# Handing the normalisation of two of four row tiles from ScalarE to VectorE in twelve adapter units

## The chip, the core and the metric

The kernel runs on one core of one Trainium2 chip. The metric is the device time of one execution in microseconds (us). Engines are named as in the profile: PE is TensorE's matmul side and PEld its weight load, DVE is VectorE, ACT is ScalarE, POOL is GpSimd, SP is SyncE, which here issues all DMAs.

## The reference

Input is `x` of 4 sequences, 512 positions, 512 features, in fp32. A first block does attention and two two-layer perceptrons. Then come three adapter layers, each of this form:

```
h = gelu(x @ W_down[e] + b_down[e])          # 512 -> 256, expert e chosen per sequence
y = x + h @ W_up[e] + b_up[e]                # 256 -> 512
y = (y - mean(y)) * rsqrt(var(y) + 1e-5)     # over the 512 features
x = y * gamma[e] + beta[e]
```

The output of the third adapter layer is the result. Three layers times four sequences make twelve units of work. The change touches only the line with the mean and the variance.

## The kernel before

Each engine runs its own list of instructions in order, and semaphores tie the lists together. The first 1050 us or so are the attention and the perceptrons, which the change leaves alone. The rest are the twelve adapter units, numbered u = 0 to 11 (layer u // 4, sequence u % 4). A unit works on four row tiles (i = 0 to 3), each 128 positions by 512 features.

What each engine does for a unit, with the line numbers of the profile:

- PE: `t_down_mm` (24 matmuls, L536, `psum<-yT,wd`), `t_up_mm` (24 matmuls, L536, `psum<-wu,h_hl`) and `t_transpose` (16 transposes of the normalised rows, L743, `psum<-ident,z`).
- ACT: `z_norm` (L998, four tiles, z times rstd plus nmr, in place), `h_gelu` (two gelus L1008 into `hf`, two casts L1013 into `h_hl`), `y_scale` (four L1022 into `yf`, and for u < 8 four casts L1027 into `yT`).
- DVE: `h_lo` (two subtractions L1354, `h_hl<-hf,h_hl`), `z_stats` (four additions L1374 that make z out of PSUM and `res`, four L1380 and four L1386 that take mean and variance), `factors` (L1348, a tiny operation that makes `nmr`, the shift, from mean and rstd), `y_lo` (four subtractions L1399, `yT<-yf,yT`, u < 8), and in units 0 to 3 `y0_rows` (L1343).
- POOL: two tiny operations (L1502, L1504) that make rstd from the variance, then for u < 8 eight operations on the row tiles: for each tile L1511 (`res<-z,bc`, times gamma) and L1513 (`res<-res,bc`, plus beta), which make the residual of the next layer.

The order is written out by hand. In step s, PE does down(s), up(s-1), transposes(s-2); ACT does z_norm(s-2), h_gelu(s), y_scale(s-2); DVE does h_lo(s), z_stats(s-1) with factors(s-1) at its end, y_lo(s-2). So on DVE the list between two `factors` is: y_lo of one unit, h_lo of another, z_stats of a third.

In units 0 to 9 one `factors` serves all four tiles; in units 10 and 11 (`FINE` = 10) it comes in two halves of two tiles. Unit 11 has another split: ACT normalises tiles 0 and 2, DVE tiles 1 and 3 (`norm_tile`, L1359).

The handover of one unit: the last L1386 lets POOL's L1502 start, L1504 follows, that lets DVE's L1348 run, that lets ACT's first L998 run, and that lets POOL's first L1511 run. On the bank side, down(s+1) on PE needs the first `y_scale` of unit s-2 on ACT, which shares a bank with it.

Of the kernel before, what the change touches and what calls it, by code (L numbers as in the profile page):

```python
# [20 lines left out]
DT = V // P  # L21
# [77 lines left out]
def build(nc, wts, xin, bias_in, codes_in, experts_in, up_w, dn_w, wdu_all, pp_all, gb_all,  # L99
          bup_all, out):  # L100
    ctx = ExitStack()
    with ctx:
# [48 lines left out]
        z = [at("z0", 104, [P, DT, V]), at("z1", 136, [P, DT, V])]  # L151
# [22 lines left out]
        rstd = sm[:, 164:172].rearrange("p (i t) -> p i t", i=2)  # L174
        nmr = sm[:, 172:180].rearrange("p (i t) -> p i t", i=2)
# [116 lines left out]
        t_nmr = sem("shift_ready")  # L292
        t_zn = sem("z_normalised")
# [4 lines left out]
        t_znv = sem("z_normalised_by_vector")  # L298
# [29 lines left out]
        def nmr_count(u, i):  # L328

            return u + 1 if u < FINE else FINE + (u - FINE) * 2 + i // 2 + 1  # L330
# [8 lines left out]
        FINE = 10  # L339
# [192 lines left out]
        def _(pe):  # L532
# [53 lines left out]
            for b in range(B - 1):  # L586
                n = b * PER
# [134 lines left out]
            def t_transpose(u, b):  # L722
                for d in range(DT):
                    if u == 11:
                        pe.wait_ge(t_z, 12 * DT)
                    elif u == 10 and d >= 2:
                        pe.wait_ge(t_yf, (u - 1) * DT + d - 1)
                    elif d >= 2:
                        pe.wait_ge(t_hf, (u + 2) * MT + d - 1)
                    elif u:  # L730
                        pe.wait_ge(t_yf, (u - 1) * DT + d + 3)
                    else:
                        pe.wait_ge(t_hf, MT + d + 1)
                    for i in range(DT):
                        if d == 0 and u == 11:

                            if i % 2:
                                pe.wait_ge(t_znv, i // 2 + 1)
                            else:
                                pe.wait_ge(t_zn, 11 * DT + i // 2 + 1)  # L740
                        elif d == 0:
                            pe.wait_ge(t_zn, u * DT + (i + 1))
                        ins = nc.tensor.transpose(tr_bank(u, d)[:, i * P:(i + 1) * P],  # L743
                                                  z[b % 2][:, i, d * P:(d + 1) * P], ident[:, :])
                    ins.then_inc(t_tr, 1)
# [16 lines left out]
        def _(act):  # L762
# [56 lines left out]
            for b in range(B - 1):  # L819
                n = b * PER  # L820
# [119 lines left out]
            for ci in range(NCH):  # L940
                p, l, c = chunk_of(ci)
                for q in range(QC):
                    for pos in range(len(LAYER_STEPS[l])):
                        n = aop_at(ci, q) + pos
# [47 lines left out]
                    act.wait_ge(y0_done, 2 + DT * (b - 2) + d + 1)  # L992
                    nc.scalar.copy(yT[b][:, 0, d, :], res[:, b, d, :]).then_inc(t_y0hi, 1)

            def z_norm(u, tiles=range(DT)):
                for i in tiles:
                    act.wait_ge(t_nmr, nmr_count(u, i))
                    nc.scalar.activation(z[u % 2][:, i, :], z[u % 2][:, i, :], ACT.Identity,  # L998
                                         scale=rstd[:, u % 2, i:i + 1], bias=nmr[:, u % 2, i:i + 1]).then_inc(t_zn, 1)
# [39 lines left out]
                    y_scale(s - 2)  # L1039
            z_norm(10)  # L1040
            y_scale(10)
            z_norm(11, (0, 2))
            y_scale(11, LAST_BY[0])


# [2 lines left out]
        def _(dve):  # L1048
# [296 lines left out]
            def factors(u, k, n):  # L1345

                dve.wait_ge(t_rstd, nmr_count(u, k))
                nc.vector.scalar_tensor_tensor(out=nmr[:, u % 2, k:k + n], in0=mv[:, u % 2, k:k + n, 0], scalar=-1.0,  # L1348
                                               in1=rstd[:, u % 2, k:k + n], op0=ALU.mult, op1=ALU.mult).then_inc(t_nmr, 1)
# [3 lines left out]
                    dve.wait_ge(t_hhi, u * MT + m + 1)  # L1353
                    nc.vector.tensor_tensor(h_hl[u % 2][:, 1, m, :], hf[m][:, :], f(h_hl[u % 2][:, 0, m, :]), ALU.subtract).then_inc(t_hlo, 1)  # L1354

            def norm_tile(i):

                dve.wait_ge(t_nmr, nmr_count(11, i))
                nc.vector.tensor_scalar(z[1][:, i, :], z[1][:, i, :], rstd[:, 1, i:i + 1], nmr[:, 1, i:i + 1],  # L1359
                                        ALU.mult, ALU.add).then_inc(t_znv, 1)  # L1360

            def z_stats(u):

                for i in range(DT + 2):
                    if i < DT:
                        dve.wait_ge(t_up, u * DT + i + 1)
                        if u >= B:
                            dve.wait_ge(t_res, (u - B) * DT + i + 1)
                        if u >= 2:

                            if u < 10:
                                dve.wait_ge(t_rmul, (u - 2) * DT + i + 1)
                            dve.wait_ge(t_tr, (u - 1) * DT)
                        nc.vector.tensor_tensor(z[u % 2][:, i, :], UP[i], res[:, u % B, i, :], ALU.add).then_inc(t_z, 1)  # L1374
                    if 1 <= i < DT + 1:
                        k = i - 1
                        dve.wait_ge(t_z, u * DT + k + 1)
                        if u >= 1:
                            dve.wait_ge(t_mv, (u - 1) * DT + k + 1)
                        nc.vector.bn_stats(stats[:, k, :], z[u % 2][:, k, :]).then_inc(t_bn, 1)  # L1380
                    if i >= 2:
                        k = i - 2
                        dve.wait_ge(t_bn, u * DT + k + 1)
                        if k == 0 and u >= 2:
                            dve.wait_ge(t_nmr, nmr_count(u - 2, DT - 1))
                        nc.vector.bn_aggr(mv[:, u % 2, k, :], stats[:, k, :]).then_inc(t_mv, 1)  # L1386
                    if i == DT and u >= FINE:
                        factors(u, 0, 2)
                if u == 11:
                    norm_tile(1)  # L1390
                if u >= FINE:
                    factors(u, 2, 2)
                else:
                    factors(u, 0, DT)

            def y_lo(u):
                for d in range(DT):
# [13 lines left out]
            for s in range(13):  # L1411
# [7 lines left out]
                    y0_rows(s + 1)  # L1419
                if 2 <= s < 10:  # L1420
                    y_lo(s - 2)
            norm_tile(3)
            out_scale(11)


# [2 lines left out]
        def _(pool):  # L1428
# [66 lines left out]
            for u in range(12):  # L1495
                i2 = u % 2

                for k, n in ((0, DT),) if u < FINE else ((0, 2), (2, 2)):
                    pool.wait_ge(t_mv, u * DT + k + n)
                    if u >= 2:  # L1500
                        pool.wait_ge(t_zn, (u - 2) * DT + k + n)
                    nc.gpsimd.tensor_scalar(ve[:, i2, k:k + n], mv[:, i2, k:k + n, 1], EPS, 1.0, ALU.add, ALU.mult).then_inc(t_ve, 1)  # L1502
                    pool.wait_ge(t_ve, nmr_count(u, k))
                    nc.gpsimd.tensor_tensor(rstd[:, i2, k:k + n], ve[:, i2, k:k + n], mhalf[:, 0:n], ALU.pow).then_inc(t_rstd, 1)  # L1504

                if u >= 8:
                    continue
                pool.wait_ge(t_bc[i2], 32 * (u // 2 + 1))
                for i in range(DT):
                    pool.wait_ge(t_zn, u * DT + i + 1)  # L1510
                    nc.gpsimd.tensor_tensor(res[:, u % B, i, :], z[i2][:, i, :], bc[i2][:, 0, :], ALU.mult).then_inc(t_rmul, 1)  # L1511
                    pool.wait_ge(t_rmul, u * DT + i + 1)
                    nc.gpsimd.tensor_tensor(res[:, u % B, i, :], res[:, u % B, i, :], bc[i2][:, 1, :], ALU.add).then_inc(t_res, 1)  # L1513
# [56 lines left out]
```

## Time and profile before

| | |
|---|---|
| median of 3 runs | 1237.94 us (1237.73 to 1240.56) |
| the profiled execution, its own time | 1236.85 us |
| span of the profiled execution | 1235.1 us |
| busy in the span | PE 1190.1, PEld 973.7, DVE 797.2, ACT 556.5, POOL 354.9 us |
| granted TensorE clock, mean | 0.994 |

The span runs from the first instruction to the last. The profiled execution's own time is 1.75 us above its span. Busy time of an engine is the sum of its instructions; a DVE instruction that is held up after it was dispatched counts as busy for as long as it lasts, so a long instruction may be one that waited. Rows of the timeline begin with start and duration in us; "x4" are four instructions shown as one row; the brackets tell how long the engine sat idle before, and who released it.

### The profile page before, as it was taken

The page shows a single profiled execution, that of the slowest core. Times are in us where ns is not written, and L with a number is a line of the kernel's source. Part 1 is how long each engine was busy: PE and PEld are TensorE (multiplying, and loading weights), DVE is VectorE, ACT ScalarE, POOL GpSimd, SP SyncE. Part 2 cuts the span into 40 slices and gives each one's busy share as a digit, 9 for nine tenths or more (in the row PEclk, how much of TensorE's full clock was granted, in tenths as well). Part 3 has the DMA queues.
Part 4 walks back from the last instruction along what each step waited for, and adds up shares of the span by engine and source line. Part 5 has one row for each costly group of instructions (what it writes and reads, how often), then busy time and mean ns, then how long its engine had stood idle before and what let it go on. Part 6 is the DMA issues. An engine that isn't in the chain of part 4 may idle for free.

```text
span 1235.1 us, 15220 instructions
## 1 busy us (share of the span) xinstructions
PE 1190.1 (96%) x5312; PEld 973.7 (79%) x5312; DVE 797.2 (65%) x1273; ACT 556.5 (45%) x1052; POOL 354.9 (29%) x347
## 2 busy tenths in 40 slices
PE   7999999899999999999998899989999999999897
PEld 5888878788887788888877688868888888788776
DVE  5444386866677746465667866585555555879986
ACT  5334353543544525252533533544343433366666
POOL 1332232510120404031311510122222220488871
PEclk9999999999999999999999999999999999999999
DMA  5755452114321302121541221411111118655544
GB/s 189 260 210 180 160 178 86 52 51 149 118 66 60 103 9 94 33 70 51 207 194 43 97 75 51 171 52 51 52 52 51 52 34 327 233 190 185 175 138 170
DMA packets 51186, 145.82 MB, mean 118 GB/s; under 512 B 6420, under 2 KB 6420, under 8 KB 46886
## 3 DMA queue, kind: packets, MB, share of 16 engines
q1 hardware_dynamic: 51110, 144.84, 33.4%
q8 instruction: 43, 0.70, 0.2%
q14 instruction: 33, 0.27, 0.1%
HBM read 108.11 MB, written 36.71 MB: 117 GB/s over the span
## 4 chain that ended last, share of the span: by engine, by line
PE 69%; DVE 12%; POOL 9%; ACT 4%; issue 3%; DMA 3%; SPq 0%; POOLq 0%; ACTq 0%; DVEq 0%
PE psum L536 69%; POOL res L1511 3%; POOL res L1513 3%; DMA prep<-wdu_dram 2%; DVE ring L1169 2%; DVE g_hl L1207 1%; ACT z L998 1%; POOL prep L1444 1%; POOL sm L1504 1%; DVE w_t L1181 1%; DVE sm L1380 1%; DVE c_op L1252 1%; DVE w_hl L1200 1%; DVE res L1273 1%; DMA wk_raw<-wts_dram 1%
## 5 line engine op out<-in xcount | busy, mean ns | idle before, releaser
L536 PE MATMUL psum<-g_hl,w_hl 128*128 128x512 f32 x1536 | 352.7, 390 | 1.9 <-DVE g L1195 1.7
L536 PE MATMUL psum<-a_op,ring 128*128 128x512 f32 x1344 | 323.7, 394 | 17.5 <-DVE w_t L1181 10.2
L536 PEld LDWEIGHTS psum<-g_hl,w_hl 128*128 128x128 f32 x1536 | 287.7, 188 | 64.2 <-DVE g L1195 4.6
L536 PEld LDWEIGHTS psum<-a_op,ring 128*128 128x128 f32 x1344 | 253.4, 190 | 76.7 <-DVE w_t L1181 12.8
L1455 POOL TENSOR_TENSOR asum<-rawp 128x256 f32<-128x256 f32 x48 | 40.2, 837 | 621.4 <-DVE ring L1169 612.3
L1207 DVE TENSOR_TENSOR g_hl<-g,g_hl 128x512 fp32r<-128x512 f32 x128 | 97.3, 765 | 113.3 <-ACT g_hl L912 111.6
L536 PE MATMUL psum<-c_op,ring 128*128 128x512 f32 x672 | 164.8, 392 | 0.5 <-DVE c_op L1252 0.5
L1169 DVE TENSOR_TENSOR ring<-asum,ring 128x256 fp32r<-128x256 f32 x192 | 107.0, 561 | 69.9 <-ACT ring L872 68.6
L536 PEld LDWEIGHTS psum<-c_op,ring 128*128 128x128 f32 x672 | 126.7, 189 | 28.2 <-DVE c_op L1252 1.9
L872 ACT CAST ring<-asum 128x256 fp32r<-128x256 f32 x192 | 76.1, 402 | 117.4 <-PE psum L536 112.9
L912 ACT CAST g_hl<-g 128x512 fp32r<-128x512 f32 x128 | 78.5, 618 | 101.2 <-PE psum L536 100.6
L889 ACT ACTIVATE g<-g,sm 128x512 f32<-128x512 f32 x96 | 69.6, 725 | 115.9 <-DVE g L1187 55.9
L1169 DVE TENSOR_TENSOR ring<-rawp,ring 128x256 fp32r<-128x256 f32 x144 | 66.2, 460 | 71.3 <-ACT ring L872 70.8
L1444 POOL TENSOR_TENSOR prep<-prep 128x512 f32<-128x512 f32 x36 | 51.6, 1438 | 131.3 <-ACT prep L783 131.3
L1225 DVE TENSOR_TENSOR res<-psum,res 128x512 f32<-128x512 f32 x96 | 65.4, 691 | 23.7 <-PE psum L536 23.7
L872 ACT CAST ring<-rawp 128x256 fp32r<-128x256 f32 x144 | 57.0, 402 | 46.1 <-PE psum L536 46.0
L536 PE MATMUL psum<-yT,wd 128*128 128x512 f32 x288 | 68.6, 394 | 6.3 <-issue 6.3
L536 PEld LDWEIGHTS psum<-yT,wd 128*128 128x128 f32 x288 | 53.1, 188 | 18.2 <-issue 7.5
L536 PE MATMUL psum<-wu,h_hl 128*128 128x512 f32 x288 | 67.4, 390 | 0.0
L536 PEld LDWEIGHTS psum<-wu,h_hl 128*128 128x128 f32 x288 | 54.0, 188 | 11.2
L896 ACT COPY u_t<-psum 128x512 f32<-128x512 f32 x32 | 18.7, 586 | 81.1 <-PE psum L536 81.1
L1200 DVE TENSOR_TENSOR w_hl<-wraw,w_hl 128x512 fp32r<-128x512 f32 x64 | 51.8, 809 | 2.7 <-ACT w_hl L903 1.3
(126 smaller groups left out, 1466.0 us busy)
## 6 DMA issues: line engine op xcount, KB each, us to landing
rawp<-up_w_dram SPq DMA_DIRECT2D x48, 512.0 KB, 3.6
wdu_split<-prep SPq DMA_DIRECT2D x36, 512.0 KB, 2.9
wraw<-dn_w_dram SPq DMA_DIRECT2D x64, 256.0 KB, 3.0
wd<-wdu_split SPq DMA_DIRECT2D x12, 1024.0 KB, 7.7
wu<-wdu_split SPq DMA_DIRECT2D x12, 1024.0 KB, 5.5
prep<-wdu_dram SPq DMA_DIRECT2D x36, 256.0 KB, 3.3
second_pair_operands<-c_op SPq DMA_DIRECT2D x7, 1024.0 KB, 6.9
a_op<-second_pair_operands SPq DMA_DIRECT2D x7, 1024.0 KB, 12.1
```

What stands on the lines that cost most here:

```text
L536: ins = nc.tensor.matmul(ps, lw(el), rw(er), start=first and i == 0, stop=last and i == 2, skip_group_check=skip)
L872: nc.scalar.copy(ring[n % RING][:, 0, :], aop_src(n)).then_inc(aop_hi, 1)
L889: nc.scalar.activation(dst, src, ACT.Gelu, bias=(cb1, mb1)[l][:, t:t + 1]).then_inc(gelu_done, 1)
L912: nc.scalar.copy(g_hl[t % GHL][:, 0, :], g[:, q, 2 * row + seq, :]).then_inc(g_hi_done, 1)
L1169: nc.vector.tensor_tensor(ring[n % RING][:, 1, :], aop_src(n), f(ring[n % RING][:, 0, :]), ALU.subtract).then_inc(aop_lo, 1)
L1200: nc.vector.tensor_tensor(w_hl[t % 2][:, 1, :], wraw[t % 2][:, :], f(w_hl[t % 2][:, 0, :]), ALU.subtract).then_inc(w_lo_done, 1)
L1207: nc.vector.tensor_tensor(g_hl[t % GHL][:, 1, :], g[:, q, 2 * row + seq, :], f(g_hl[t % GHL][:, 0, :]), ALU.subtract).then_inc(g_lo_done, 1)
L1225: nc.vector.tensor_tensor(dst, bank[4 * seq + m], dst, ALU.add).then_inc(d_evac, 1)
L1444: nc.gpsimd.tensor_tensor(prep[i][:, 1, :], prep[i][:, 1, :], prep[i][:, 0, :], ALU.subtract).then_inc(p_lo, 1)
L1455: nc.gpsimd.tensor_tensor(dst[:, 0, :], src[:, 2, :], src[:, 3, :], ALU.add).then_inc(sums_done, 1)
L1511: nc.gpsimd.tensor_tensor(res[:, u % B, i, :], z[i2][:, i, :], bc[i2][:, 0, :], ALU.mult).then_inc(t_rmul, 1)
L1513: nc.gpsimd.tensor_tensor(res[:, u % B, i, :], res[:, u % B, i, :], bc[i2][:, 1, :], ALU.add).then_inc(t_res, 1)
```

## The change

- ACT's `z_norm` does tiles 0 and 2 of every unit, not all four.
- DVE's `norm_tile(u, i)` does tiles 1 and 3 of every unit, right behind the `factors` of that unit. In units 0 to 9 both follow the one `factors`; in units 10 and 11 tile 1 stands ahead of the second half of `factors`, and tile 3 behind it.
- In unit 11 the order on DVE stays what it was: its tile 3 stood behind the loop and now stands at the end of the last `z_stats`.
- PE, and POOL before it writes rstd or reads z, wait for two counters in place of one: `t_zn` (ACT's tiles) and `t_znv` (DVE's).

```diff
-            def z_norm(u, tiles=range(DT)):
-                for i in tiles:
+            def z_norm(u):
+                for i in (0, 2):
                     act.wait_ge(t_nmr, nmr_count(u, i))
...
-            def norm_tile(i):
-
-                dve.wait_ge(t_nmr, nmr_count(11, i))
-                nc.vector.tensor_scalar(z[1][:, i, :], z[1][:, i, :], rstd[:, 1, i:i + 1], nmr[:, 1, i:i + 1],
+            def norm_tile(u, i):
+
+                dve.wait_ge(t_nmr, nmr_count(u, i))
+                nc.vector.tensor_scalar(z[u % 2][:, i, :], z[u % 2][:, i, :], rstd[:, u % 2, i:i + 1], nmr[:, u % 2, i:i + 1],
                                         ALU.mult, ALU.add).then_inc(t_znv, 1)
...
-                if u == 11:
-                    norm_tile(1)
+                if u < FINE:
+                    factors(u, 0, DT)
+                norm_tile(u, 1)
                 if u >= FINE:
                     factors(u, 2, 2)
-                else:
-                    factors(u, 0, DT)
+                norm_tile(u, 3)
...
                     if u >= 2:
-                        pool.wait_ge(t_zn, (u - 2) * DT + k + n)
+                        pool.wait_ge(t_zn, 2 * (u - 2) + (k + n) // 2)
+                        pool.wait_ge(t_znv, 2 * (u - 2) + (k + n) // 2)
...
-                    pool.wait_ge(t_zn, u * DT + i + 1)
+                    pool.wait_ge((t_zn, t_znv)[i % 2], 2 * u + i // 2 + 1)
```

In PE's `t_transpose` the wait of the first column of tiles becomes `pe.wait_ge((t_zn, t_znv)[i % 2], 2 * u + i // 2 + 1)`.

The order on DVE in the middle of the adapters, from one `factors` to the z of the next unit (z_stats of one unit ends with the BN_AGGR row; yf and yT are the unit before it, hf and h_hl a later one; all line numbers from L743 on are six lower in the changed kernel). Before:

```order
L1386 BN_AGGR sm<-sm 128x2 x2
L1348 SCALAR_TENSOR_TENSOR sm<-sm 128x4
L1399 TENSOR_TENSOR yT_114<-yf_120,yT_114 128x512
L1399 TENSOR_TENSOR yT_114<-yf_121,yT_114 128x512
L1399 TENSOR_TENSOR yT_114<-yf_122,yT_114 128x512
L1399 TENSOR_TENSOR yT_114<-yf_123,yT_114 128x512
L1354 TENSOR_TENSOR h_hl_128<-hf_132,h_hl_128 128x512
L1354 TENSOR_TENSOR h_hl_128<-hf_133,h_hl_128 128x512
L1374 TENSOR_TENSOR z_127<-psum,res 128x512 x2
```

The same place in the changed kernel:

```order
L1380 BN_AGGR sm<-sm 128x2 x2
L1342 SCALAR_TENSOR_TENSOR sm<-sm 128x4
L1353 TENSOR_SCALAR z_126<-z_126,sm 128x512 x2
L1393 TENSOR_TENSOR yT_114<-yf_120,yT_114 128x512
L1393 TENSOR_TENSOR yT_114<-yf_121,yT_114 128x512
L1393 TENSOR_TENSOR yT_114<-yf_122,yT_114 128x512
L1393 TENSOR_TENSOR yT_114<-yf_123,yT_114 128x512
L1348 TENSOR_TENSOR h_hl_128<-hf_132,h_hl_128 128x512
L1348 TENSOR_TENSOR h_hl_128<-hf_133,h_hl_128 128x512
L1368 TENSOR_TENSOR z_127<-psum,res 128x512 x2
```

Two instructions on z stand between `factors` and the first y_lo; everything else keeps its place. The order on ACT at the same place, before:

```order
L998 ACTIVATE z_127<-z_127,sm 128x512 x4
L1008 ACTIVATE hf_132<-psum,sm 128x512
L1008 ACTIVATE hf_133<-psum,sm 128x512
L1013 CAST h_hl_129<-hf_132 128x512
L1013 CAST h_hl_129<-hf_133 128x512
L1022 ACTIVATE yf_120<-psum,sm 128x512
```

and in the changed kernel:

```order
L992 ACTIVATE z_127<-z_127,sm 128x512 x2
L1002 ACTIVATE hf_132<-psum,sm 128x512
L1002 ACTIVATE hf_133<-psum,sm 128x512
L1007 CAST h_hl_129<-hf_132 128x512
L1007 CAST h_hl_129<-hf_133 128x512
L1016 ACTIVATE yf_120<-psum,sm 128x512
```

Two of the four instructions on z are gone there, ahead of the gelus and the y_scale. The end of DVE's list for unit 10, changed kernel:

```order
L1342 SCALAR_TENSOR_TENSOR sm<-sm 128x2
L1380 BN_AGGR sm<-sm 128x2
L1353 TENSOR_SCALAR z_126<-z_126,sm 128x512
L1342 SCALAR_TENSOR_TENSOR sm<-sm 128x2
L1353 TENSOR_SCALAR z_126<-z_126,sm 128x512
L1368 TENSOR_TENSOR z_127<-psum,res 128x512 x2
```

The two TENSOR_SCALAR rows are new there; the second stands between the last `factors` of unit 10 and the first z of unit 11.

## Rows read from the trace of the kernel before

**Rows 1.** The chain of waits in one adapter unit: start, us, engine, output, line

```profile
1139.62 1.03 POOL sm L1504
1140.87 0.83 ACT z L998
1141.83 1.38 POOL res L1511
```

**Rows 2.** Busy time by stretch, factors to factors: stretch, length, engines, PEclk, DMA

```profile
1111.21:1125.94 14.73, 14.73 (x75) 12.44 (x74) 13.22 (x20) 9.96 (x16) 13.06 (x10) 1.00 0.68 193
...
1184.79:1199.50 14.71, 13.28 (x66) 10.67 (x65) 13.20 (x19) 9.86 (x16) 13.04 (x10) 1.00 0.42 144
```

**Rows 3.** Timeline of DVE over one period

```profile
1140.67 0.16 DVE L1348 SCALAR_TENSOR_TENSOR sm<-sm 128x4 f32<-128x4 f32 x1 [1.46 <-POOL sm L1504]
1140.75 4.67 DVE L1399 TENSOR_TENSOR yT<-yf,yT 128x512 fp32r<-128x512 f32 x4
...
1145.49 3.32 DVE L1354 TENSOR_TENSOR h_hl<-hf,h_hl 128x512 fp32r<-128x512 f32 x2
...
1148.72 1.28 DVE L1374 TENSOR_TENSOR z<-psum,res 128x512 f32<-128x512 f32 x2
...
1153.63 0.29 DVE L1386 BATCH_NORM_AGGREGATE sm<-sm 128x2 f32<-128x6 f32 x2
```

**Rows 4.** Timeline of POOL over the same period

```profile
1141.83 1.36 POOL L1511 TENSOR_TENSOR res<-z,bc 128x512 f32<-128x512 f32 x1 [1.19 <-ACT z L998]
...
1144.84 1.72 POOL L1511 TENSOR_TENSOR res<-z,bc 128x512 f32<-128x512 f32 x1
...
1152.68 1.30 POOL L1513 TENSOR_TENSOR res<-res,bc 128x512 f32<-128x512 f32 x1
```

**Rows 5.** Timeline of ACT and PE in the same period

```profile
1140.87 2.93 ACT L998 ACTIVATE z<-z,sm 128x512 f32<-128x512 f32 x4 [4.87 <-DVE sm L1348]
...
1146.75 1.60 PE L536 MATMUL psum<-yT,wd 128*128 128x512 f32 x6 [1.10 <-issue]
```

**Rows 6.** Timeline of DVE, third and fourth y_lo of the period alone

```profile
1141.95 1.79 DVE L1399 TENSOR_TENSOR yT<-yf,yT 128x512 fp32r<-128x512 f32 x1
...
1143.67 1.76 DVE L1399 TENSOR_TENSOR yT<-yf,yT 128x512 fp32r<-128x512 f32 x1
```

**Rows 7.** Timeline of DVE, unit 8, where POOL has no row tiles

```profile
1199.50 0.16 DVE L1348 SCALAR_TENSOR_TENSOR sm<-sm 128x4 f32<-128x4 f32 x1 [1.45 <-POOL sm L1504]
1199.58 2.49 DVE L1399 TENSOR_TENSOR yT<-yf,yT 128x512 fp32r<-128x512 f32 x4
1204.32 1.29 DVE L1354 TENSOR_TENSOR h_hl<-hf,h_hl 128x512 fp32r<-128x512 f32 x2 [2.24 <-ACT h_hl L1013]
```

**Rows 8.** Timeline of DVE, end of unit 11: factors and normalisation

```profile
1228.07 0.16 DVE L1348 SCALAR_TENSOR_TENSOR sm<-sm 128x2 f32<-128x2 f32 x1 [0.86 <-POOL sm L1504]
1228.27 0.55 DVE L1359 TENSOR_SCALAR z<-z,sm 128x512 f32<-128x512 f32 x1
```

**Rows 9.** Durations by line, ns min/median/max, first and last start us, forms

```profile
L1273 DVE TENSOR_SCALAR res<-res x8: 416/959/1526, 1054.8 to 1060.5; 128x512 f32<-128x512 f32 x8
...
L1502 POOL TENSOR_SCALAR sm<-sm x14: 191/193/451, 1078.4 to 1226.8; 128x4 f32<-128x4 f32 x10, 128x2 f32<-128x2 f32 x4
```

**Rows 10.** Timeline of DVE and POOL, unit 1: a near tie

```profile
1096.16 2.49 DVE L1399 TENSOR_TENSOR yT<-yf,yT 128x512 fp32r<-128x512 f32 x4
...
1097.93 1.86 POOL L1511 TENSOR_TENSOR res<-z,bc 128x512 f32<-128x512 f32 x1 [4.32 <-ACT z L998]
...
1097.96 0.68 DVE L1399 TENSOR_TENSOR yT<-yf,yT 128x512 fp32r<-128x512 f32 x1
```

**Rows 11.** Timeline of DVE, units 9 and 10

```profile
1212.58 1.29 DVE L1354 TENSOR_TENSOR h_hl<-hf,h_hl 128x512 fp32r<-128x512 f32 x2 [0.27 <-ACT h_hl L1013]
...
1220.64 0.16 DVE L1348 SCALAR_TENSOR_TENSOR sm<-sm 128x2 f32<-128x2 f32 x1 [1.10 <-POOL sm L1504]
1220.75 1.29 DVE L1374 TENSOR_TENSOR z<-psum,res 128x512 f32<-128x512 f32 x2
```

More of the change, by code:

```diff
@@ L734, in t_transpose @@
                     for i in range(DT):
-                        if d == 0 and u == 11:
-                            if i % 2:
-                                pe.wait_ge(t_znv, i // 2 + 1)
-                            else:
-                                pe.wait_ge(t_zn, 11 * DT + i // 2 + 1)
-                        elif d == 0:
-                            pe.wait_ge(t_zn, u * DT + (i + 1))
+                        if d == 0:
+                            pe.wait_ge((t_zn, t_znv)[i % 2], 2 * u + i // 2 + 1)
                         ins = nc.tensor.transpose(tr_bank(u, d)[:, i * P:(i + 1) * P],
@@ L1041, in _ @@
             y_scale(10)
-            z_norm(11, (0, 2))
+            z_norm(11)
             y_scale(11, LAST_BY[0])
@@ L1388, in z_stats @@
                         factors(u, 0, 2)
-                if u == 11:
-                    norm_tile(1)
+                if u < FINE:
+                    factors(u, 0, DT)
+                norm_tile(u, 1)
                 if u >= FINE:
                     factors(u, 2, 2)
-                else:
-                    factors(u, 0, DT)
+                norm_tile(u, 3)
             def y_lo(u):
@@ L1421, in _ @@
                     y_lo(s - 2)
-            norm_tile(3)
             out_scale(11)
```

## The prediction

> **What bounds the kernel now.** The chain of waits comes first, because only it says which engine a change must touch. In an adapter unit in the middle it runs POOL's rstd, ACT's first normalised tile, then POOL's eight operations on row tiles [rows 1], and the same again a unit later. The reader is to see that ACT has one tile in it, the first, and that tiles 1, 2 and 3 aren't there. The windows from `factors` to `factors` give the period: six of them, from 1111.21 to 1199.50, 14.73 to 14.71 us each, with DVE busy 13.2, POOL 13.04, ACT 9.86 of it [rows 2]. So ACT, which is relieved, has about 4.9 us to spare (it sits idle 4.87 for `factors` [rows 5]), and DVE, which is burdened, has next to none: it runs without a gap from `factors` at 1140.67 to the last aggregate, which ends at 1153.92, and then only waits for POOL's rstd [rows 3].
>
> Is DVE as critical as POOL? POOL's last row operation ends at 1152.68 + 1.30 = 1153.98 [rows 4], DVE's last aggregate at 1153.92 [rows 3]. They finish within 0.1 us of each other, and rstd of the next unit needs both. POOL shows as the chain by a hair. Work added to DVE between `factors` and the last aggregate lengthens the period one for one.
>
> Why does DVE take 13.25 us? Its four y_lo take 4.67 and its two h_lo 3.32 [rows 3]; in unit 8, where POOL has no row tiles, the same instructions take 2.49 and 1.29 [rows 7]. So 4.2 us of a period are DVE held up by POOL. The third y_lo alone takes 1.79 and the fourth 1.76 [rows 6], and POOL's operation beside them 1.72 instead of 1.30 [rows 4]. The two engines take turns: one DVE instruction with both inputs in SBUF, one POOL operation, and so on. A step of this alternation is 1143.67 + 1.76 - (1141.95 + 1.79) = 1.69 us of DVE's time [rows 6], against 2.49 / 4 = about 0.61 for one that goes free [rows 7]: each more instruction that gets into the alternation costs DVE 1.08. Now the first two y_lo go free, since POOL's first operation comes only at 1141.83 [rows 4], 1.16 after `factors`; the other two and both h_lo, four in all, are in it.
>
> **The change, part by part.** *Taken from ACT:* 2 of 4 tiles, 2.93 / 4 = 0.73 each, 1.46 per unit [rows 5]. In the middle this buys nothing for the period: ACT's first tile keeps its time, so POOL's first operation does too. It lets the gelus and the y_scale come 1.4 earlier, and so PE's next down, which now waits 1.10 [rows 5]; PE then waits later, for z.
>
> *Given to DVE, by itself:* the last unit shows one: it starts 0.20 after `factors` and takes 0.545 (shown as 0.55) [rows 8]. Neighbours overlap by 0.08 (0.68 of a free y_lo against 0.61 from one to the next), so two take 0.46 each. The first y_lo moves from 0.08 after `factors` to 0.20 + 2 x 0.46 = 1.12: +1.04 us. The two normalisations meet no POOL operation, as they are done before 1.16.
>
> *By collision:* the y_lo now begin when POOL does. The first is dispatched at 1.12, POOL's first operation at 1.16. If the y_lo goes first, POOL starts after it, and y_lo 2 to 4 and both h_lo are in the alternation: five in place of four, +1.08. If POOL goes first, six: +2.16. The nearest row is unit 1, where a y_lo was dispatched 0.03 after POOL's operation and still went first: it took 0.68, POOL 1.86 [rows 10]. In the period above POOL had 0.12 and won [rows 4, 6]. Here the y_lo is ahead by 0.04, so I take +1.08. Bounds: 0 (the count stays four) and 2.16.
>
> That makes 1.04 + 1.08 = **2.12 per period**, 12.7 for the six. POOL has then five held-up operations instead of four, at 0.4 each, and starts 0.6 later, 1.0 in all; it is no longer the last, DVE is, by 1.1.
>
> Here a rule enters. A tensor_scalar of DVE with both ends in SBUF takes 0.42 alone and up to 1.53 beside POOL [rows 9], and POOL's L1502, 0.19 elsewhere, took 0.45 beside a normalisation in unit 11 [rows 9]. The Trainium skill ("SBUF — State Buffer", "Who interferes with whom") says that VectorE and GpSimd share one pair of SBUF ports under an exclusive lock, taken by tensor_scalar in a two-port mode and by instructions with two SBUF inputs, and that whoever issues first blocks the other fully. By that rule the sum is the one above; without it, by plain durations, it would be 1.04 per period, the low rival below.
>
> *Period 1 to 2* differs: four y0_rows stand between `factors` and y_lo, so the y_lo slide 1.04 from 1096.16 to 1097.2 while POOL's first operation comes at 1097.93 [rows 10]. Two y_lo go free, not four; the latter two join the two h_lo in the alternation. DVE's shift is less than 1.04 + 2.16, because POOL's operation, which now waits until 1098.5 for the last y_lo, goes when the second is through: from 1098.4 on four steps of 1.69 end at 1105.1, where the z of unit 2 began at 1104.58. I take +0.7; bounds 0 and 1.7. *Period 0 to 1:* nothing, POOL has its eight row operations there, and no y_lo exists yet.
>
> *From unit 8 on* POOL has no row tiles, so nobody collides. The h_lo there waited for ACT until 4.82 after `factors` [rows 7]; ACT is 1.46 faster, but DVE is busy until 1.12 + 4 x 0.61 = 3.5: **-1.3**. In unit 9 DVE's slack ahead of h_lo is only 0.27 [rows 11] and 0.92 + 0.12 of normalisation goes ahead of it, while ACT's cast comes 1.3 earlier with the whole stretch: +0.7. In unit 10 the second normalisation stands between `factors` and the z of unit 11, now 0.11 apart [rows 11], then 0.20 + 0.46: +0.6. Sum 0.0; bounds -1.3 (both hidden) and +1.0. Unit 11 is as it was. The new waits on PE and POOL are for counters that are complete by then, nothing: z 1 and 3 are ready at 0.74 and 1.20 after `factors`, before ACT's tile 2.
>
> **The sum.** 0.7 + 12.7 + 0.0 = 13.4. The profiled execution took 1236.85, so it would take 1250.3; the median of the runs, 1237.94, lies 1.1 above it, and I forecast **1251.3**.
>
> **The rivals.**
>
> 1. *POOL wins the tie.* Then both extra instructions join: 3.2 per period, 19.2 for six, and up to 1.7 in period 1 to 2: 1258.8. For it: the margin is 0.04 us, worked out from rounded rows, and a normalisation that is 0.15 longer, or a y_lo that needs a little to ask, tips it. Against it: the near tie of unit 1 [rows 10]. The skill's sentence that issue order decides would make this the case wherever POOL is dispatched first; here that is not so by the sum.
> 2. *Only the plain durations count.* If DVE's extra work leaves four in the alternation, as when POOL's first operation also slips past the second y_lo, 7 x 1.04 = 7.3 remain: 1245.2. Against it: POOL takes the ports as soon as one DVE instruction lets go [rows 6].
> 3. *Faster, through PE's wait for ACT.* PE's down waits 1.10 for the first y_scale [rows 5]; with ACT 1.4 earlier that wait goes, six times, and 1.3 in unit 8: 6.6 + 1.3 = 7.9 less, 1230.0. It decides if DVE has more than 1.04 us of slack before the last aggregate. Against it stand the gapless DVE and the 0.06 between the two ends [rows 3, 4]; for it, that 4.2 us of DVE are waiting, which could move rather than add.
> 4. *No change.* DVE's normalisations take the place of held-up time exactly, and the tail gives 1.3: 1237. The same evidence is against it.
>
> **How the numbers follow.** The forecast 0.68, its own range 1249 to 1254 (period 2.0 to 2.3, first period 0 to 1.7, tail -1.3 to +1.0). POOL first 0.16, plain durations 0.07, faster 0.05, no change 0.04. A range of 1247 to 1260 takes in the forecast and POOL-first, 0.84 less their edges. A measurement of this kernel can tell 0.3%, 3.7 us, from no change: slower 0.68 + 0.16 + 0.07 = 0.91, within 0.04, faster 0.05.
>
> **What would show it.** Right: windows from `factors` to `factors` of 16.8 us; DVE without a gap in them and POOL idle about 1 us ahead of L1502 with DVE's aggregate as releaser; the first y_lo 0.6 to 0.7 long and the next three and both h_lo near 1.7; POOL's first row operation about 1.9 long; the normalisations 0.55. POOL first: the first y_lo is the long one, windows near 18. Plain durations: windows near 15.8. Wrong altogether: windows of 14.7 or less, with PE's down starting earlier and the total following it. The tail is wrong if from the `factors` of unit 8 to the end it is not 35.6 us, as now [rows 7] to the span of 1235.1.

## The result and the profile after

The changed kernel took **1251.38 us** (median, 1247.97 to 1252.55, 6 runs), the one before 1237.78 in the same sessions (1235.68 to 1240.56): ratio 1.0104, 95% interval 1.0091 to 1.0118. It is slower by 13.6 us, where 13.4 was forecast. The size came out almost as forecast; the way there did not. One of the ten executions of the first kernel with a shared residual (below) took 3632 us, for a reason that stays open, and its ratio is taken without it.

The profiled execution took 1247.97, its span is 1246.1, 11.0 longer than before. From the `factors` of unit 0 to the end it is 1246.1 - 1077.65 = 168.45 against 1235.1 - 1079.79 = 155.31, 13.1 more; the part ahead of it, which the change does not touch, was 2.1 shorter in this execution.

The windows from `factors` to `factors`, first and last of the six with row tiles (as [rows 2]):

```profile
1110.11:1126.70 16.59, 16.59 (x83) 13.94 (x82) 9.90 (x21) 8.55 (x14) 14.92 (x10) 1.00 0.51 159
...
1193.16:1209.78 16.62, 13.36 (x64) 10.63 (x64) 9.90 (x22) 8.45 (x14) 14.94 (x10) 1.00 0.36 127
```

The period is 16.61 instead of 14.71, +1.90. The reader is to see that DVE's busy time *fell*, from 13.2 to 9.90, although it has two instructions more (busy time includes the time in which an instruction is held up), and that POOL's rose from 13.04 to 14.94, by exactly the 1.90. So DVE no longer waits for POOL, and POOL waits more.

The timeline of one period, DVE, POOL, ACT and PE (as [rows 3 to 6]):

```profile
1143.33 0.16 DVE L1342 SCALAR_TENSOR_TENSOR sm<-sm 128x4 f32<-128x4 f32 x1 [6.68 <-POOL sm L1498]
1143.52 1.52 ACT L992 ACTIVATE z<-z,sm 128x512 f32<-128x512 f32 x2 [8.17 <-DVE sm L1342]
1143.52 1.00 DVE L1353 TENSOR_SCALAR z<-z,sm 128x512 f32<-128x512 f32 x2
1144.44 2.49 DVE L1393 TENSOR_TENSOR yT<-yf,yT 128x512 fp32r<-128x512 f32 x4
...
1144.48 4.80 POOL L1505 TENSOR_TENSOR res<-z,bc 128x512 f32<-128x512 f32 x1 [1.19 <-ACT z L992]
...
1146.85 1.29 DVE L1348 TENSOR_TENSOR h_hl<-hf,h_hl 128x512 fp32r<-128x512 f32 x2
...
1152.95 0.31 DVE L1380 BATCH_NORM_AGGREGATE sm<-sm 128x2 f32<-128x6 f32 x2
...
1157.23 1.29 POOL L1507 TENSOR_TENSOR res<-res,bc 128x512 f32<-128x512 f32 x1
...
1147.99 6.40 PE L536 MATMUL psum<-yT,wd 128*128 128x512 f32 x24 [0.53 <-issue]
```

Down to the start of POOL's first row operation nearly everything is as forecast: `factors` at 1143.33, both normalisations in 1.00 together, the first y_lo at 1144.44, that is 1.11 after `factors` (forecast 1.12), POOL's first operation 0.04 behind it. One thing is off already: the second normalisation ends at 1143.52 + 1.00 = 1144.52, 0.04 after POOL's operation has started, where the prediction had both done before. Then the picture parts from the forecast. That operation lasts 4.80, not 1.9. The four y_lo take 2.49 and the two h_lo 1.29, the free durations of [rows 7]: six DVE instructions with both inputs in SBUF run one behind the other, the last ends at 1146.85 + 1.29 = 1148.14, and POOL's operation ends 1.14 later. POOL was kept out of the whole run. Afterwards its seven other operations take 1.30 each, and DVE, done at 1153.26, waits 6.68 for POOL's rstd.

The chain of waits over the same stretch (as [rows 1]) names the new bound:

```profile
1142.27 1.03 POOL sm L1498
...
1143.52 0.82 ACT z L992
...
1144.48 4.81 POOL res L1505
...
1157.24 1.28 POOL res L1507
1158.53 0.09 issue
1158.61 0.20 POOL sm L1496
```

It is POOL from end to end, with no DVE in it but `factors`. In numbers: 1.15 to POOL's first operation, 4.80 for it, 9.25 for the seven others with their gaps, 1.41 to the next `factors`: 16.61.

The tail, DVE (as [rows 7, 11]):

```profile
1209.78 0.16 DVE L1342 SCALAR_TENSOR_TENSOR sm<-sm 128x4 f32<-128x4 f32 x1 [6.68 <-POOL sm L1498]
...
1213.30 1.29 DVE L1348 TENSOR_TENSOR h_hl<-hf,h_hl 128x512 fp32r<-128x512 f32 x2
...
1221.12 0.16 DVE L1342 SCALAR_TENSOR_TENSOR sm<-sm 128x4 f32<-128x4 f32 x1 [1.40 <-POOL sm L1498]
...
1228.94 0.16 DVE L1342 SCALAR_TENSOR_TENSOR sm<-sm 128x2 f32<-128x2 f32 x1 [0.44 <-POOL sm L1498]
```

Unit 8 takes 11.34 for 12.63, unit 9 7.83 for 7.15, and unit 10 0.59 more (1228.94 to the `factors` of unit 11 at 1236.72 is 7.78; before, 1219.29 to 1226.47, 7.18): -1.29, +0.68, +0.6.

### The profile page after: what moved, and what is told of

It is laid out like the page before. It is cut to its first block, busy times and chain, and to the rows that moved or that the text cites. A ratio compares the mean times of both kernels' runs of the same rounds, so it can differ in the third digit from the quotient of the medians.

```text
span 1246.1 us, 15220 instructions
## 1 busy us (share of the span) xinstructions
PE 1192.1 (96%) x5312; PEld 975.0 (78%) x5312; DVE 783.6 (63%) x1295; ACT 541.6 (43%) x1030; POOL 367.5 (29%) x347
## 4 chain that ended last, share of the span: by engine, by line
PE 76%; DVE 9%; POOL 9%; issue 3%; ACT 2%; DMA 0%; SPq 0%; POOLq 0%; DVEq 0%; ACTq 0%
PE psum L536 75%; POOL res L1505 5%; POOL res L1507 3%; DVE ring L1163 2%; DVE g_hl L1201 1%; POOL sm L1498 1%; DVE w_t L1175 1%; DVE c_op L1246 1%; DVE w_hl L1194 1%; PE psum L570 1%; DVE res L1267 1%; DVE g L1181 1%; DVE sm L1374 1%; ACT z L992 1%; DMA wk_raw<-wts_dram 0%
## 5 line engine op out<-in xcount | busy, mean ns | idle before, releaser
L1505 POOL TENSOR_TENSOR res<-z,bc 128x512 f32<-128x512 f32 x32 | 65.0, 2030 | 12.6 <-ACT z L992 12.6
## 6 DMA issues: line engine op xcount, KB each, us to landing
a_op<-second_pair_operands SPq DMA_DIRECT2D x7, 1024.0 KB, 13.2
```

## The experiments

Periods are starts of `factors` to the next, units 2 to 7, in the profiled execution; "first operation" is POOL's first row operation of such a unit, and POOL "asks" at the moment at which the profile has it start. Fillers are instructions whose results nobody reads. Ratios are against the kernel before, with 95% intervals; the first four kernels (e1 to e4) were executed twice each, the others 4 to 10 times. A question ran through all of them: why is POOL kept out here, when before it took turns with DVE [rows 6]?

**A pause behind the first y_lo** (e1). The changed kernel with a short instruction that has only one SBUF input:

```
                 for d in range(DT):
+                    if d == 1:
+                        nc.vector.bn_stats(junk, ident[:, :])
                     dve.wait_ge(t_yhi, u * DT + d + 1)
```

> The changed kernel, plus one small DVE instruction on a constant (statistics of 128 elements, one SBUF input, about 0.2 us) between the first and the second y_lo of a unit. In the changed kernel POOL's first row operation of a unit lasts 4.80 us and DVE's six two-input instructions run through without a pause. Theory A (POOL gets no turn while two-input instructions of DVE follow each other without a pause; any pause lets it in): the first row operation falls to about 1.9 us, the two engines then take turns, y_lo 2 to 4 and both h_lo take 1.7 each, DVE becomes the bound and a period is about 17.0 us (now 16.6), so the total rises by some 3 us, to 1251 to 1254. Theory B (POOL is shut out by something else, the two-port normalisations ahead or simply DVE coming first): the operation stays near 4.9, the period at 16.6 to 16.8, the total at that of the changed kernel.

1252.92 us, ratio 1.0119 (1.0090 to 1.0149). The period is 16.81. DVE and POOL in one:

```profile
1147.76 1.00 DVE L1354 TENSOR_SCALAR z<-z,sm 128x512 f32<-128x512 f32 x2
1148.68 0.68 DVE L1396 TENSOR_TENSOR yT<-yf,yT 128x512 fp32r<-128x512 f32 x1
1149.29 0.28 DVE L1394 BATCH_NORM_STATS2 sm<-ident 128x6 f32<-128x128 f32 x1
1149.49 4.94 DVE L1396 TENSOR_TENSOR yT<-yf,yT 128x512 fp32r<-128x512 f32 x3
1154.36 3.47 DVE L1349 TENSOR_TENSOR h_hl<-hf,h_hl 128x512 fp32r<-128x512 f32 x2
...
1148.72 1.79 POOL L1508 TENSOR_TENSOR res<-z,bc 128x512 f32<-128x512 f32 x1 [1.19 <-ACT z L993]
```

Three y_lo in 4.94 and two h_lo in 3.47: five in turns, the first operation 1.79, DVE without a gap and POOL waiting for its aggregate. That is the forecast's picture and close to its numbers (a period of 16.8, a first operation of about 1.9), and it is brought about by 0.20 us in which DVE runs nothing with two SBUF inputs. The pause seems to add nothing by itself: the second y_lo ends 3.49 after `factors`, and at 3.49 too in the kernel with one scaling instruction below, where POOL gets in without a pause.

The pause seems to help only while POOL is already waiting. In unit 1 of the same kernel POOL asks at the end of the pause, 0.03 ahead of the second y_lo:

```profile
1098.68 0.68 DVE L1396 TENSOR_TENSOR yT<-yf,yT 128x512 fp32r<-128x512 f32 x1
1099.28 0.28 DVE L1394 BATCH_NORM_STATS2 sm<-ident 128x6 f32<-128x128 f32 x1
1099.48 1.87 DVE L1396 TENSOR_TENSOR yT<-yf,yT 128x512 fp32r<-128x512 f32 x3
...
1099.45 3.06 POOL L1508 TENSOR_TENSOR res<-z,bc 128x512 f32<-128x512 f32 x1 [4.32 <-ACT z L993]
```

It is kept out of all three y_lo behind the pause, with an operation of 3.06. On this one occasion a pause of 0.20 us ahead of POOL's request did not prevent the lock-out.

**One tile instead of two** (e2) on VectorE, units 0 to 10 (`norm_tile(u, 3)` for unit 11 alone, ScalarE's `z_norm` over tiles 0, 2, 3, the waits counted to match):

> The changed kernel with only tile 1 on DVE (tiles 0, 2, 3 on ACT) in units 0 to 10; unit 11 as it is. The first y_lo is dispatched 0.66 after factors, the second 1.26, POOL's first row operation 1.16, which is 0.10 ahead of the second y_lo (in the kernel before it is 0.13 ahead of the third, and gets in). Theory A: if POOL gets in, five instructions take turns with it and DVE's period is 14.71 + 0.46 + 0.12 + 1.08 = 16.4; if not, POOL waits for the whole row of y_lo and h_lo and its period is 16.61 - 0.46 = 16.15. Plain durations (no collision) would give 14.71 + 0.58 = 15.3. Total for 7 periods: 1248, 1247 or 1241 against 1236 to 1238 before.

1247.73 us, ratio 1.0077 (1.0047 to 1.0108), period 16.32 to 16.37:

```profile
1145.68 0.55 DVE L1363 TENSOR_SCALAR z<-z,sm 128x512 f32<-128x512 f32 x1
1146.14 2.36 DVE L1404 TENSOR_TENSOR yT<-yf,yT 128x512 fp32r<-128x512 f32 x2
...
1146.63 1.32 POOL L1516 TENSOR_TENSOR res<-z,bc 128x512 f32<-128x512 f32 x1 [1.19 <-ACT z L1002]
```

POOL asks 0.49 into the first y_lo, its first operation takes 1.32, and turns follow. So half the change costs 1.63 of a period and the second half 0.27 more: the collision is bought with the first tile.

**Fillers with one SBUF input**, two (e3) and one (e4), in the kernel before, ScalarE keeping all four tiles:

```
                     factors(u, 0, DT)
+                    for j in range(2):
+                        nc.vector.bn_stats(junk[:, 6 * j:6 * j + 6], bup0[:, 0, :])
```

> The kernel before (ACT does all four tiles) plus two DVE instructions behind factors in units 0 to 9 that take no shared port (statistics of a constant 128x512 tile, one SBUF input, 0.60 from one to the next). They move the first y_lo to 0.08 + 1.2 = 1.28 after factors, behind POOL's first row operation at 1.16. Theory A: POOL is first, its operation lasts 1.3, all six two-input instructions take turns with it: DVE's period is 14.71 + 1.2 + 2.16 = 18.1, slower than the changed kernel though ACT and the normalisation play no part; total about 1236 + 6 x 3.4 + 1 = 1258. Theory B (the two-port normalisation is what hurts): about 14.71 + 1.2 = 15.9 and a total near 1245.

> The kernel before plus one such filler: the first y_lo goes at 0.68 after factors, the second at 1.28, POOL asks at 1.16, between them. Theory A with POOL getting in, as it does before the third y_lo in the kernel before with the same 0.12: five instructions take turns, period 14.71 + 0.6 + 1.08 = 16.4, DVE without a gap. If POOL is kept out instead: its first row operation lasts about 4.3, period about 16.1, DVE with a gap of 4 us before factors. Theory B: 15.3.

Two fillers: 1258.29, ratio 1.0163 (1.0131 to 1.0194), period 17.97:

```profile
1149.33 1.28 DVE L1397 BATCH_NORM_STATS2 sm<-bup 128x6 f32<-128x512 f32 x2
1150.53 5.05 DVE L1402 TENSOR_TENSOR yT<-yf,yT 128x512 fp32r<-128x512 f32 x3
...
1150.40 1.27 POOL L1514 TENSOR_TENSOR res<-z,bc 128x512 f32<-128x512 f32 x1 [1.19 <-ACT z L999]
```

POOL is 0.13 ahead of the first y_lo, and six instructions take turns. This is rival 1 as it was priced (1258.8), and it gives the price of a turn: 17.97 - 16.81 = 1.16, of which 0.16 is a first y_lo at 1.28 instead of 1.12 after `factors`, so 1.0 for the forecast's 1.08. One filler: 1248.70, ratio 1.0085 (1.0054 to 1.0116), period 16.32 to 16.39, the same as one tile: in this pair only the delay and the count of turns show, not what DVE does in it, nor that ScalarE is relieved.

**The relief alone** (e5). In units 0 to 10 ScalarE normalises tiles 0 and 2, and tiles 1 and 3 are left unnormalised, with the waits for them:

```
-                norm_tile(u, 1)
+                if u == 11:
+                    norm_tile(u, 1)
...
-                norm_tile(u, 3)
+                if u == 11:
+                    norm_tile(u, 3)
```

> ACT normalises tiles 0 and 2 as in the changed kernel, and nobody normalises tiles 1 and 3 in units 0 to 10 (that part of the computation is left out); DVE has no added instruction there. This is ACT's relief alone. If ACT is off the path, as the windows say: the six periods stay 14.7, the period of unit 8 loses 1.3, the total is 1.5 to 3 us below the kernel before. If PE's wait for ACT's y_scale is worth something: the six periods shrink by up to 1.1 each and the total falls by 8 or so, to 1229.

1237.37, ratio 0.9998 (0.9985 to 1.0011); periods 14.69 to 14.74 for 14.70 to 14.73, unit 8 11.22 for 12.63. One period, and PE's down in it:

```profile
1140.90:1155.60 14.70, 13.51 (x68) 10.94 (x66) 13.25 (x20) 8.45 (x15) 13.03 (x10) 1.00 0.53 179
...
1145.28 5.72 PE L536 MATMUL psum<-yT,wd 128*128 128x512 f32 x24 [1.09 <-issue]
```

ScalarE's two tiles are worth nothing while POOL has row tiles, and 1.4 us once, in unit 8. The total fell by only 0.6, not by the 1.5 to 3 expected, and no change lies in its interval: behind the last `factors` the profiled execution has 0.6 more again (7.6 for 7.0), with transposes at a granted clock of 0.50.

**Fillers of 100 (e6) and of 293 (e7) elements** (`bn_stats(junk, bup0[:, 0, 0:100])`, `0:293`), to let POOL ask at other points of the second y_lo:

> The kernel before plus one filler of 100 elements behind factors (one SBUF input, no shared port, about 0.18 us), so that POOL asks for its first row operation 0.30 into the second y_lo (0.47 in the kernel before and in e2 and e4, where it got in; 0.04 and 0.17 in the changed kernel, where it did not). Theory C (POOL gets in only if it asks in the short free time at an instruction's end, about 0.45 or more into it; if it asks earlier it must wait for a pause of DVE): POOL waits until the four y_lo are through, 2.65 after factors, and its first operation lasts about 2.8; the h_lo come later for want of ACT's cast, so only they take turns, and the period is about 15.3, with POOL last. Theory D (POOL gets in behind the instruction that runs when it asks, if that began some time before): first operation 1.5, period 14.71 + 0.18 = 14.9.

> The same with a filler of 293 elements (about 0.38 us): POOL asks 0.10 into the second y_lo. Theory C: first row operation about 3.0, period about 15.5, POOL last, DVE with a gap before factors; this would be the shut-out of the changed kernel with no normalisation on DVE. Theory D: first operation 1.8, then turns, period 14.71 + 0.38 = 15.1. If the shut-out needs the two-port normalisation ahead of it, it does not show here.

1238.78 (1.0006, 0.9995 to 1.0016) and 1239.93 (1.0017, 1.0004 to 1.0031); periods 14.85 to 14.90 and 15.03 to 15.08. With 293 elements:

```profile
1142.26 0.46 DVE L1396 BATCH_NORM_STATS2 sm<-bup 128x6 f32<-128x293 f32 x1
...
1142.63 4.65 DVE L1401 TENSOR_TENSOR yT<-yf,yT 128x512 fp32r<-128x512 f32 x4
1143.34 1.71 POOL L1513 TENSOR_TENSOR res<-z,bc 128x512 f32<-128x512 f32 x1 [1.19 <-ACT z L999]
```

POOL asked 0.31 and 0.11 into the second y_lo and got in right behind it (first operation 1.52 and 1.71). That is theory D. So without normalisations on DVE the moment at which POOL asks does not keep it out, and a delay that leaves the count of turns at four costs its own length: +0.17 and +0.34.

**The kind of the filler** (e9). The kernel before with two scaling instructions in place of the two bn_stats:

```
                     factors(u, 0, DT)
+                    dve.wait_ge(t_nmr, nmr_count(u, 1))
+                    for j in range(2):
+                        if u >= 1:
+                            dve.wait_ge(t_spare, 2 * u - 1 + j)
+                        nc.vector.tensor_scalar(spare[:, j, :], bup0[:, 0, :], rstd[:, u % 2, 1:2], nmr[:, u % 2, 1:2],
+                                                ALU.mult, ALU.add).then_inc(t_spare, 1)
```

> The kernel before, plus two tensor_scalar instructions of 128x512 with both ends in SBUF and scalars read from SBUF behind factors in units 0 to 9; they write to spare memory that nobody reads, and ScalarE normalises all four tiles as before. Only the kind of the two fillers differs from the kernel with two bn_stats fillers (period 17.95, POOL first and six turns). Theory A (two back-to-back instructions of this kind are what shuts POOL out of the whole run that follows): POOL's first row operation in a middle unit 4.5 to 4.9 us long, y_lo 0.6 each, period about 16.6, total about 1251. Theory B (the kind does not matter, the state of POOL and ScalarE in the changed kernel does): turns, POOL's first operation under 2 us, y_lo of 1.7, period 16.8 to 18, total 1251 to 1258.

1249.33, ratio 1.0100 (1.0084 to 1.0115), period 16.36 (one of the six 16.14):

```profile
1145.03 1.00 DVE L1401 TENSOR_SCALAR spare<-bup,sm 128x512 f32<-128x512 f32 x2
1145.95 2.49 DVE L1407 TENSOR_TENSOR yT<-yf,yT 128x512 fp32r<-128x512 f32 x4
1149.65 2.37 DVE L1356 TENSOR_TENSOR h_hl<-hf,h_hl 128x512 fp32r<-128x512 f32 x2 [1.21 <-ACT h_hl L1015]
...
1145.99 3.58 POOL L1519 TENSOR_TENSOR res<-z,bc 128x512 f32<-128x512 f32 x1 [1.19 <-ACT z L1000]
```

POOL is kept out of all four y_lo and gets in when DVE pauses 1.21 for ScalarE's cast. So the lock-out comes with the two scaling instructions, not with who normalises. The size 4.5 to 4.9 was wrong: with four tiles on ScalarE the h_lo are not ready, and the run has four instructions, not six. In the changed kernel the cast comes early enough to close that pause, and its period is *longer* by 16.61 - 16.36 = 0.25: by this comparison, freeing ScalarE cost time.

**The two normalisations apart** (e10; `bn_stats(junk, ident[:, :])` between them, units 0 to 9):

> The changed kernel with one bn_stats of 128 elements (0.2 us) between its two normalisations in units 0 to 9, so that they are no longer back to back. Theory A (it takes two of them back to back): POOL gets in, the first y_lo comes 0.2 later and so after POOL has asked, turns of 1.69, six of them, period 18.0 to 18.2, total about 1259. Theory B (two normalisations in the run are enough, wherever they stand in it): POOL's first row operation is 4.9 to 5.1 us long, y_lo 0.6 each, period about 16.8, total about 1252.5.

1253.94, ratio 1.0123 (1.0108 to 1.0139), period 16.79:

```profile
1149.07 0.53 DVE L1354 TENSOR_SCALAR z<-z,sm 128x512 f32<-128x512 f32 x1
1149.51 2.49 DVE L1396 TENSOR_TENSOR yT<-yf,yT 128x512 fp32r<-128x512 f32 x4
...
1149.36 4.99 POOL L1508 TENSOR_TENSOR res<-z,bc 128x512 f32<-128x512 f32 x1 [1.19 <-ACT z L993]
```

They need not be back to back. And POOL asks here 0.15 *ahead* of the first y_lo, during a normalisation, and is still kept out of it and of the five behind it.

**One scaling instruction, at nearly the same moment** (e12). As with two scaling fillers, but the first of them a `bn_stats(junk, bup0[:, 0, :])`:

> The kernel before, plus one bn_stats and behind it one tensor_scalar to spare memory in units 0 to 9, in place of two tensor_scalar. The first y_lo is then dispatched at about 1.13 us after factors, 0.02 to 0.04 ahead of POOL's first row operation, as in the changed kernel and in the one with two scaling fillers. Theory A (it takes two scaling instructions in the run): POOL gets in behind the first y_lo, first operation 1.8 us, five turns, period 16.8 to 17.0, total about 1253. Theory B (one is enough; what let POOL in with one tile on VectorE was that it asked 0.49 us into an instruction): first operation 3.6 us, y_lo 0.6 each, period 16.4, total about 1249.5.

1252.07, ratio 1.0117 (1.0093 to 1.0141). Five of the six periods show turns (first operation 1.78 to 1.82, period 16.78 to 16.86, as one of them below), and one, in the same program with the same 0.02 to 0.03 between the two starts, shows the lock-out (3.60, period 16.35).

```profile
1164.45 0.53 DVE L1402 TENSOR_SCALAR spare<-bup,sm 128x512 f32<-128x512 f32 x1
1164.89 5.72 DVE L1408 TENSOR_TENSOR yT<-yf,yT 128x512 fp32r<-128x512 f32 x4
...
1164.92 1.78 POOL L1520 TENSOR_TENSOR res<-z,bc 128x512 f32<-128x512 f32 x1 [1.19 <-ACT z L1001]
```

"It takes two" is thus too strict. Counted over units 1 to 7: with no scaling instruction behind `factors` (before, the relief alone, and the fillers of bn_stats) POOL was never kept out of more than one instruction; with one (this kernel and the one-tile kernel) in 2 of 14; with two and no pause behind them (five kernels) in 35 of 35. The moment does not explain this: with two, POOL was kept out when it asked 0.15 or 0.02 ahead of a y_lo, and 0.04, 0.17 or 0.49 into one; with none it got in behind one instruction at 0.03 ahead, 0.11, 0.31 and 0.47. Nor is it that the last scaling instruction is still running when POOL asks (until about 0.05 later in units 2 to 7, here and in the changed kernel), as in unit 1 it was over 3 us before. What in them decides stays open.

**Using the lock-out** (e8, e11). If DVE's run keeps POOL out at 0.60 us an instruction, POOL's work can move into the run. VectorE takes the residual of the tiles it normalises, behind h_lo, and POOL keeps tiles 0 and 2:

```
+            def residual(u):
+                for i in (1, 3):
+                    nc.vector.tensor_tensor(res[:, u % B, i, :], z[u % 2][:, i, :], bc[u % 2][:, 0, :], ALU.mult).then_inc(t_rmulv, 1)
...
+                    nc.vector.tensor_tensor(res[:, u % B, i, :], res[:, u % B, i, :], bc[u % 2][:, 1, :], ALU.add).then_inc(t_resv, 1)
...
-                for i in range(DT):
+                for i in (0, 2):
```

> The changed kernel, with DVE also doing the residual (times gamma, plus beta) of tiles 1 and 3 in units 0 to 7, four two-input instructions behind h_lo; POOL keeps tiles 0 and 2. If POOL is shut out while DVE's row of two-input instructions lasts, and is the bound only because eight row operations of 1.31 follow: DVE's row is ten instructions, to 7.1 after factors; POOL's four operations end at 12.4, DVE's last aggregate at 12.3, the period is about 13.8 against 14.7 before and 16.6 in the changed kernel; total about 1231 to 1233. If POOL gets in and they take turns, DVE is the bound: 4 x 1.69 for the turns, period about 16.0 to 17, total near 1250. PE needs 13.0 per unit, so no less than that.

In units 0 to 7: 1239.12, ratio 1.0004 (0.9993 to 1.0016), not the 1231 to 1233 expected. The period is 13.79, as worked out, but the two ahead of it are 16.29 and 20.53 for 13.87 and 18.59. In units 2 to 7 alone:

> The changed kernel with the residual of tiles 1 and 3 on VectorE in units 2 to 7 alone; units 0 and 1 are as in the changed kernel. If what spoilt the kernel with the residual in units 0 to 7 was its first two periods (16.29 and 20.53 for 13.87 and 18.59), these are 13.9 and 18.6 now and the six that follow stay at 13.8: against the kernel before +1.0 - 6 x 0.92 + 0.7 = -3.8, about 1234. If the lateness of PE and ScalarE that was seen there comes from the residual in any unit, the period 2 to 3 is above 15 and the total near that of the kernel before.

**1233.84**, ratio 0.9967 (0.9957 to 0.9978): below the kernel before as well. The first two periods are 13.88 and 18.59, the six 13.79 to 13.81.

```profile
1139.37 1.00 DVE L1365 TENSOR_SCALAR z<-z,sm 128x512 f32<-128x512 f32 x2
1140.28 2.49 DVE L1420 TENSOR_TENSOR yT<-yf,yT 128x512 fp32r<-128x512 f32 x4
1142.69 1.29 DVE L1360 TENSOR_TENSOR h_hl<-hf,h_hl 128x512 fp32r<-128x512 f32 x2
1143.89 1.28 DVE L1412 TENSOR_TENSOR res<-z,bc 128x512 f32<-128x512 f32 x2
1145.10 1.28 DVE L1415 TENSOR_TENSOR res<-res,bc 128x512 f32<-128x512 f32 x2
...
1140.32 7.22 POOL L1534 TENSOR_TENSOR res<-z,bc 128x512 f32<-128x512 f32 x1 [1.19 <-ACT z L1004]
```

POOL sits behind ten instructions for 7.22, and the period is still 0.9 shorter than before: four operations of 1.3 left POOL (-5.24), four of 0.60 joined the run (+2.41), from 16.61. Why the residual hurts in units 0 and 1 was not taken apart further than that it goes when they are left alone.

## Why the prediction came out as it did

- *What bounds the kernel, and that ScalarE's relief buys nothing in the middle:* right. The relief alone left the periods at 14.7; rival 3's -6.6 did not appear. PE's down did come earlier there, 1145.28 - 1140.61 = 4.67 after `factors` instead of 6.08, but its wait stayed (1.09 for 1.10), and the period with it. In the changed kernel the wait is 0.53.
- *The delay of the y_lo, +1.04:* right to 0.01, and so is the order of the tie: y_lo first, POOL 0.04 behind. That the normalisations "are done before 1.16" was wrong by the prediction's own rows (0.20 + 0.46 + 0.545 = 1.20); unit 1, where POOL asks 3 us later and is kept out too, speaks against this as the cause.
- *By collision, +1.08:* **this step failed.** It said that POOL starts after the first y_lo and that y_lo 2 to 4 and both h_lo take turns with it. POOL got nothing until all six were through. The six then ran free: DVE's last aggregate ends 9.93 after `factors` instead of 13.25, later work and all. The loss moved to POOL: its busy time less rstd and eight free operations is 14.95 - 1.21 - 8 x 1.30 = 3.3, where the four held-up ones of before had cost 13.04 - 1.21 - 10.4 = 1.4. That difference, 1.9, is the period's. That POOL, not DVE, is last is the other half of the same error.
- *Its sizes:* a period +1.90 for 2.12. The pause behind the first y_lo shows what the forecast's mechanism gives here, 16.81. So the lock-out was the cheaper of the two, by 0.2 (and by 0.4 with one scaling filler, where both happen: 16.35 against 16.78), 11.4 instead of 12.7 for the six.
- *Against rival 2 it was argued that* POOL takes the ports as soon as one DVE instruction lets go [rows 6]. That held in every kernel without the scaling instructions. With two of them it held only where DVE paused while POOL waited. Rivals 2 and 4 remain wrong all the same: a second cost came on top of the delay.
- *Period 1 to 2:* +1.03 for +0.7, within its bounds. There too POOL was kept out, behind y_lo 2 to 4 of that unit: 2.88 where 1.86 stood in [rows 10].
- *The tail, 0.0:* unit 8 -1.29, unit 9 +0.68, unit 10 +0.6, for -1.3, +0.7, +0.6. By the prediction's own sign the tail was wrong all the same: from the `factors` of unit 8 to the end it took 1246.1 - 1209.78 = 36.3, not 35.6. Behind the last `factors` the profiled execution has 0.75 more (7.78 for 7.03): its last 14 transposes took 3.25 at a granted clock of 0.50 (1.2 GHz) throughout; before, they took 2.16, the first 1.17 of it at 1.00 (2.4 GHz) and the rest at 0.50. PE's idle times ahead were 3.32 and 1.10, for 2.35 and 0.66. The kernel with a filler of 100 elements, whose code and idle times there are those of before (2.36, 0.65), shows the same 3.25 at 0.50, so it happens without the change. All six kernels with normalisations on VectorE in units 0 to 10 show it, though, so whether the change has a part in it stays open.
- *The sum:* 1.03 + 11.4 + 0.0 + 0.75 = 13.2, the 13.1 of the span; the medians differ by 13.6. The total was met by luck, not because the collision was foreseen: the two ways of colliding cost nearly the same, and what the six periods fell short by (11.4 for 12.7) came back as 0.3 in period 1 to 2 and 0.75 in the last transposes, a term that the sum did not have.

The Trainium skill ("SBUF — State Buffer", "Who interferes with whom") has it that VectorE and GpSimd lock one another out of a shared pair of SBUF ports, one instruction at a time, and that issue order decides. The turns of [rows 6] agree with this. The changed kernel does not: the loser's operation lasted 4.80 us, through six instructions of 0.60, and with the normalisations apart it had asked 0.15 ahead of the y_lo that went first.

## What to carry to other kernels

Before moving work onto VectorE, find the moment at which GpSimd's first operation arrives and count the two-input VectorE instructions behind it: each cost 1.0 to 1.08 us of VectorE in turns here, or 0.60 of GpSimd if GpSimd was kept out, and a delay of 0.17 us that changed neither cost only itself. Where GpSimd is kept out, try giving VectorE its operations too: 0.60 against 1.30 us each; it paid in units 2 to 7 and not in units 0 and 1. Relieving an engine that sits idle is worth a look for harm as well as for gain, since its pauses may be what lets another in.

## What the hardware showed that was not expected

- A waiting GpSimd operation can be kept out of a whole run of VectorE instructions: 3.58 us behind four y_lo, 4.80 behind six, 7.22 behind ten, ending each time 1.13 to 1.16 after the last of them. Until then only turns had been seen, at 1.69 us of VectorE each.
- It came with tensor_scalar instructions (SBUF to SBUF, scalars from SBUF) ahead in the run, even when GpSimd asked after they were done; four instructions with a PSUM input in between (unit 1) did not lift it. A pause of 0.20 us let in a GpSimd operation that was waiting, but did not help one that asked at its end. With a single tensor_scalar the same program showed both.
- Eight tensor_scalar with constant scalars had shown turns before [rows 9]; whether it is the scalars read from SBUF was not tried, nor whether it is the whole tile that these instructions write and the bn_stats fillers do not.
